# A two-pass projection, diagonal blocks placed by transfers, and own roots for the last two tiles in a two-layer graph network

## The chip, the cores and the metric

The kernel runs on the 8 cores of one Trainium2 chip. Each core computes one of the eight graphs of the batch, with no traffic between cores. The time is that of the slowest core, in microseconds (us) on the device. PE is TensorE (PEld its weight loads), DVE is VectorE, ACT is ScalarE, POOL is GpSimd, and SP is the queue that issues all transfers.

## The reference

```python
# layer 0, for one graph: x is 1024 x 256, adj is 1024 x 1024
deg = sum(adj, -1, keepdims=True)
agg = adj @ x / maximum(deg, 1e-6)
out = relu(concatenate([x, agg], 1) @ W.T)          # W is 256 x 512
x = layernorm(x + out)
# layer 1
Ah = adj + eye(1024);  dh = rsqrt(sum(Ah, -1))
out = relu((dh[:, None] * Ah * dh[None, :]) @ x @ kernel + bias)
x = layernorm(x + out)
```

Everything is float32. Each matrix that goes through TensorE is split into a rounded part (`_hi`) and the remainder (`_lo`), and a product is the sum of three matmuls: hi by hi, hi by lo and lo by hi.

## The kernel before, in words

The 1024 nodes of a graph are eight tiles of 128 rows, called 0 to 7; the 256 features are two halves f = 0, 1. The work of a core is one straight program for each engine, written out by hand, with semaphores between the engines. Its stages on TensorE:

1. **Warm-up.** Matmuls on a tile of ones (`keep_busy`, L576), 14 of them, while the first data travels.
2. **Projection** (`first_products` L581, loop L651). For tile t, both halves of the weights are multiplied at once: a bank of PSUM gets y[t] = x[t] W2' in columns 0 to 255 and x[t] W1' in columns 256 to 511, by six matmuls 512 columns wide (three for each f). That is 48 matmuls. The first two are issued as soon as half of w and tile 0 are there; then 10 filler matmuls; then the rest, tile by tile. xT comes in five transfers (`XT_GROUPS`), w in two (L167 to L171).
3. **Reading y.** For each tile ScalarE writes `y_hi` and copies x W1' into `x1` (`read_y`, L222), and VectorE writes `y_lo` (`lower_y`, L335).
4. **Splitting adj.** Eight transfers of 512 KB bring adj; ScalarE rounds each (`round_adj`, L228) and VectorE subtracts (`lower_adj`, L340).
5. **Aggregation** (`aggregate`, L611). For each tile 24 matmuls of 256 or 258 columns; the two extra columns are ones and give the degree. Bank t is overwritten. 192 matmuls.
6. **Residual, layer norm and roots of layer 0**, by pairs of tiles q = 0 to 3. On VectorE `residual0(q)` (L344) does the division, relu, residual and the statistics; ScalarE takes the square roots (`root0`, L232); `inverse_roots0(q)` (L373) turns them into 1/sqrt by five small dependent operations and the negated mean; ScalarE normalizes and writes the scaled `x1s_hi` (`norm0`, L237); `lower_x1s(q)` (L389) writes `x1s_lo`. VectorE's order is L503 to L512: three of the eight `lower_adj` come between or behind the first of these.
7. **Gather of layer 1** (`gather`, L623), in three pieces of 512, 256 and 256 nodes. For each source tile j it needs `x1s` of tile j and the diagonal block of adj with 1 added. Piece 0 takes six matmuls 512 columns wide for each j; the tiles 6 and 7 are awaited together (L670, L671), and their 12 matmuls come last.
8. **Projection of layer 1** (`project1`), second residual and layer norm, stores.

The diagonal blocks of A + I are made by GpSimd (L199 to L210): it adds the identity to block t of adj, waits until aggregation t is done with the plain block, and then writes the rounded value and the remainder straight into `a_hi` and `a_lo`. Ahead of block 1 it also computes `k_lo` (L202). All loads stand in SP's queue in the order of L167 to L179, with nothing to wait for; behind them are the stores.

Of the kernel before, what the change touches and what calls it, by code (L numbers as in the profile page):

```python
# [4 lines left out]
F32 = mybir.dt.float32  # L5
F32R = mybir.dt.float32r
# [12 lines left out]
XT_GROUPS = ((0, 1), (1, 2), (2, 4), (4, 6), (6, 8))  # L19
WARM = 14  # L20
FILL = 10
# [5 lines left out]
def gnn_two_layers(nc, adjT, x, xT_first, xT_pairs, w, k, bias, out, out_last):  # L27
# [7 lines left out]
    with ctx:  # L35
# [10 lines left out]
        diag = sb("adj_diag", [P, T, P])  # L46
        ident = sb("ident", [P, P])
        xt_raw = sb("xt_raw", [P, T, FT, P], F32, LINE)
        xt_hi = sb("xt_hi", [P, T, FT, P], F32R, LINE)
        xt_lo = sb("xt_lo", [P, T, FT, P], F32R, LINE)  # L50

        w_raw = sb("w_raw", [P, FT, 2 * F])
# [44 lines left out]
        w_loaded = [sem(f"w_loaded{f}") for f in range(FT)]  # L97
        xt_loaded = [sem(f"xt_loaded{g}") for g in range(len(XT_GROUPS))]
# [7 lines left out]
        xt_hi_dve, xt_hi_act, xt_lo_done = sem("xt_hi_dve"), sem("xt_hi_act"), sem("xt_lo_done")  # L106
        y_done, y_lo_done, xw1_out = sem("y_done"), sem("y_lo_done"), sem("xw1_out")
        adj_hi_done, adj_lo_done = sem("adj_hi_done"), sem("adj_lo_done")
# [41 lines left out]

        @block.sync
        def _(sp):
            def load_xt(g):
                t0, t1 = XT_GROUPS[g]
                source = xT_first[g] if g < 2 else xT_pairs[g - 2]
                sp.dma_start(xt_raw[:, t0:t1], source).then_inc(xt_loaded[g], 16)
# [7 lines left out]
            def load_w(f):  # L164
                sp.dma_start(w_raw[:, f], w[f]).then_inc(w_loaded[f], 16)
# [25 lines left out]
        def _(pool):  # L191
# [21 lines left out]
        def _(act):  # L213
# [3 lines left out]
            def round_xt(g):  # L217
                t0, t1 = XT_GROUPS[g]
                act.wait_ge(xt_loaded[g], 16)
                copy(xt_hi[:, t0:t1], xt_raw[:, t0:t1]).then_inc(xt_hi_act, 1)  # L220

            def read_y(t):  # L222

                act.wait_ge(y_done, t + 1)
                copy(y_hi[:, t, 0:F], banks[:, t, 0:F])
# [6 lines left out]
            def root0(q):  # L232
                act.wait_ge(var0_done, q + 1)
                nc.scalar.activation(s[:, 2 * q:2 * q + 2], v[:, 2 * q:2 * q + 2], ACT.Sqrt,
                                     scale=0.25).then_inc(root0_done, 1)

            def norm0(q):  # L237
                act.wait_ge(nb_done, q + 1)
                for t in (2 * q, 2 * q + 1):
                    nc.scalar.activation(x1[:, t], x1[:, t], ACT.Identity, scale=inv[:, t, 1:2],  # L240
                                         bias=nb[:, t:t + 1]).then_inc(x1_done, 1)
                for t in (2 * q, 2 * q + 1):
# [30 lines left out]
            for f in range(FT):  # L273
# [470 lines left out]
```

## Time and profile before

| | |
|---|---|
| time, median of 3 runs | 78.87 us (78.62 to 79.23) |
| time of the profiled execution | 79.3 us |
| span of the profiled execution, slowest core (core 2) | 77.5 us |
| spans of the 8 cores | 75.4 to 77.5 us |
| PE busy | 69.1 us (89%) |
| DVE busy | 55.1 us (71%) |
| ACT busy | 34.7 us (45%) |
| POOL busy | 16.1 us (21%) |

The time of an execution is 1.8 us above the span of its slowest core. Busy shares are averages over stages; which engine sets the pace changes along the span. A matmul's record lasts longer than its distance to the next one, since matmuls are pipelined: the pace of TensorE is read from start to start.

### The profile page before, as it was taken

The page shows a single profiled execution, that of the slowest core. Times are in us where ns is not written, and L with a number is a line of the kernel's source. Part 1 is how long each engine was busy: PE and PEld are TensorE (multiplying, and loading weights), DVE is VectorE, ACT ScalarE, POOL GpSimd, SP SyncE. Part 2 cuts the span into 40 slices and gives each one's busy share as a digit, 9 for nine tenths or more (in the row PEclk, how much of TensorE's full clock was granted, in tenths as well). Part 3 has the DMA queues.
Part 4 walks back from the last instruction along what each step waited for, and adds up shares of the span by engine and source line. Part 5 has one row for each costly group of instructions (what it writes and reads, how often), then busy time and mean ns, then how long its engine had stood idle before and what let it go on. Part 6 is the DMA issues. An engine that isn't in the chain of part 4 may idle for free.

```text
span 77.5 us, 1294 instructions; the slowest of 8 cores (75.4 to 77.5 us)
## 1 busy us (share of the span) xinstructions
PE 69.1 (89%) x456; PEld 64.0 (83%) x456; DVE 55.1 (71%) x175; ACT 34.7 (45%) x74; POOL 16.1 (21%) x32
## 2 busy tenths in 40 slices
PE   3969999999999999999999999989999999997000
PEld 3959888888999999999999887768999999996000
DVE  1055828399798999999999999123359973886960
ACT  6024648798984631631181451904101182417650
POOL 3000001000048059989962200000000000000000
PEclk9999999999999999999999999999999999999965
DMA  0969999999999100000000000000000012020303
GB/s 19 281 119 295 321 294 311 326 361 353 330 342 314 62 4 0 0 0 8 0 0 0 0 0 0 0 0 0 0 8 0 4 40 95 25 110 0 135 4 135
DMA packets 3462, 8.33 MB, mean 108 GB/s; under 512 B 384, under 2 KB 1024, under 8 KB 3456
## 3 DMA queue, kind: packets, MB, share of 16 engines
q1 hardware_dynamic: 3456, 8.26, 32.9%
q8 instruction: 3, 0.05, 0.3%
q14 instruction: 3, 0.02, 0.1%
HBM read 7.21 MB, written 1.05 MB: 107 GB/s over the span
## 4 chain that ended last, share of the span: by engine, by line
PE 52%; DVE 30%; issue 5%; DMA 5%; ACT 4%; SPq 0%; ACTq 0%
PE banks L566 52%; DVE x L361 5%; DMA xt_raw<-xT_first 5%; DVE x1s_lo L392 4%; DVE stats L365 3%; DVE adj_lo L320 3%; DVE rs_value L370 2%; DVE neg_mean_rstd L386 2%; ACT x L240 1%; DVE rs_sum L382 1%; DVE moments L368 1%; DVE u L404 1%; DVE rs_corr L379 1%; DVE rs_inverse L384 1%; DVE x L356 1%
## 5 line engine op out<-in xcount | busy, mean ns | idle before, releaser
L566 PE MATMUL banks<-y_hi,adj_hi 128*128 128x258 f32 x64 | 18.1, 283 | 0.0
L566 PE MATMUL banks<-y_hi,adj_lo 128*128 128x258 f32 x64 | 18.0, 281 | 0.0
L566 PE MATMUL banks<-y_lo,adj_hi 128*128 128x256 f32 x64 | 18.0, 281 | 0.0
L566 PE MATMUL banks<-adj_hi,x1s_hi 128*128 128x256 f32 (+1 forms) x48 | 15.4, 322 | 0.3 <-DVE x1s_lo L392 0.3
L566 PE MATMUL banks<-adj_hi,x1s_lo 128*128 128x256 f32 (+1 forms) x48 | 15.3, 319 | 0.0
L566 PE MATMUL banks<-adj_lo,x1s_hi 128*128 128x256 f32 (+1 forms) x48 | 15.3, 319 | 0.0
L566 PEld LDWEIGHTS banks<-y_lo,adj_hi 128*128 128x128 f32 x64 | 12.1, 189 | 0.0
L566 PEld LDWEIGHTS banks<-y_hi,adj_hi 128*128 128x128 f32 x64 | 12.1, 189 | 0.0
L566 PEld LDWEIGHTS banks<-y_hi,adj_lo 128*128 128x128 f32 x64 | 12.1, 189 | 0.0
L320 DVE TENSOR_TENSOR adj_lo<-adj_raw,adj_hi 128x1024 fp32r<-128x1024 f32 x8 | 9.7, 1232 | 1.0 <-ACT adj_hi L215 1.0
L566 PEld LDWEIGHTS banks<-adj_hi,x1s_hi 128*128 128x128 f32 x48 | 9.0, 188 | 1.4 <-DVE x1s_lo L392 0.7
L566 PEld LDWEIGHTS banks<-adj_hi,x1s_lo 128*128 128x128 f32 x48 | 9.0, 188 | 0.7
L566 PEld LDWEIGHTS banks<-adj_lo,x1s_hi 128*128 128x128 f32 x48 | 9.0, 188 | 0.7
L215 ACT ACTIVATE adj_hi<-adj_raw 128x1024 fp32r<-128x1024 f32 x8 | 8.3, 1068 | 1.4 <-DMA adj_raw<-adjT 1.3
L204 POOL TENSOR_TENSOR adj_diag<-adj_raw,ident 128x128 f32<-128x128 f32 x8 | 6.2, 769 | 10.0 <-DMA adj_raw<-adjT 10.0
L240 ACT ACTIVATE x<-x,neg_mean_rstd,rs_inverse 128x256 f32<-128x256 f32 x8 | 4.4, 594 | 7.4 <-DVE neg_mean_rstd L386 7.4
L566 PE MATMUL banks<-w_hi,xt_hi 128*128 128x512 f32 x16 | 6.8, 434 | 0.6 <-DVE xt_hi L483 0.6
L566 PE MATMUL banks<-warm 128*128 128x256 f32 x24 | 5.7, 422 | 1.2 <-DVE warm L479 1.2
L566 PE MATMUL banks<-w_hi,xt_lo 128*128 128x512 f32 x16 | 6.6, 420 | 0.0
L566 PEld LDWEIGHTS banks<-warm 128*128 128x128 f32 x24 | 5.4, 329 | 1.3 <-DVE warm L479 1.2
L404 DVE SCALAR_TENSOR_TENSOR u<-banks,rs_inverse,bias_sb 128x256 f32<-128x256 f32 x8 | 3.7, 478 | 3.6 <-PE banks L566 3.6
L207 POOL CAST adj_hi<-adj_diag 128x128 fp32r<-128x128 f32 x8 | 3.4, 423 | 12.8 <-PE banks L566 12.4
(71 smaller groups left out, 117.7 us busy)
## 6 DMA issues: line engine op xcount, KB each, us to landing
adj_raw<-adjT SPq DMA_DIRECT2D x8, 512.0 KB, 11.4
x_sb<-x SPq DMA_DIRECT2D x2, 512.0 KB, 14.1
xt_raw<-xT_pairs SPq DMA_DIRECT2D x3, 256.0 KB, 5.7
out<-x SPq DMA_DIRECT2D x3, 256.0 KB, 2.0
w_raw<-w SPq DMA_DIRECT2D x2, 256.0 KB, 3.6
xt_raw<-xT_first SPq DMA_DIRECT2D x2, 128.0 KB, 4.3
k_raw<-k SPq DMA_DIRECT2D x1, 256.0 KB, 17.0
out_last<-x SPq DMA_DIRECT2D x2, 128.0 KB, 1.7
```

What stands on the lines that cost most here:

```text
L204: nc.gpsimd.tensor_tensor(diag[:, t], raw[:, t, t], ident[:], ALU.add).then_inc(diag_sum, 1)
L207: nc.gpsimd.tensor_copy(a_hi[:, t, cols(t)], diag[:, t]).then_inc(diag_hi_done, 1)
L215: return nc.scalar.activation(o, i, ACT.Copy)
L240: nc.scalar.activation(x1[:, t], x1[:, t], ACT.Identity, scale=inv[:, t, 1:2], bias=nb[:, t:t + 1]).then_inc(x1_done, 1)
L320: return nc.vector.tensor_tensor(o, a, hi.bitcast(F32), ALU.subtract)
L361: nc.vector.scalar_tensor_tensor(x1[:, t], x1[:, t], 0.0, x_sb[:, t], ALU.max, ALU.add).then_inc(resid0_done, 1)
L365: nc.vector.bn_stats(stats[:, t], x1[:, t]).then_inc(stats0_done, 1)
L370: nc.vector.tensor_scalar(v[:, 2 * q:2 * q + 2, 1], moments[:, 2 * q:2 * q + 2, 1], LN_EPS, None, ALU.add).then_inc(var0_done, 1)
L386: nc.vector.scalar_tensor_tensor(nb[:, at], moments[:, at, 0], -1.0, inv[:, at, 1], ALU.mult, ALU.mult).then_inc(nb_done, 1)
L392: nc.vector.scalar_tensor_tensor(x1s_lo[:, t], x1[:, t], inv[:, t, 0:1], x1s_hi[:, t].bitcast(F32), ALU.mult, ALU.subtract).then_inc(x1s_l ...
L404: nc.vector.scalar_tensor_tensor(u1[:, t % 2], proj1_bank(t), inv[:, t, 0:1], bias_sb[:], ALU.mult, ALU.add).then_inc(u1_done, 1)
L566: return nc.tensor.matmul(o, stationary, moving, start=start, stop=stop)
```

## The change

- **w and xT.** The first transfer holds the half f = 0 of w and of the first two tiles of xT (384 KB). The others are xT tiles 2 and 3 for f = 0, tiles 4 to 7 for f = 0, the other half of w, and xT for f = 1 in two transfers of four tiles. The bytes in total are the same.
- **Projection in two passes.** All eight tiles are multiplied for f = 0 (24 matmuls, into eight banks), then all eight for f = 1 (24 more). The filler is gone and the warm-up is 24 matmuls. The rounding of xT tile 0 moves from VectorE to ScalarE, and that of adj tile 0 from ScalarE to VectorE.
- **Reading y.** `y_hi` signals by itself, so that `y_lo` no longer waits for the copy of x W1'; these copies (`read_xw1`) are spread between the `round_adj`, and `aggregate(t)` waits for them.
- **Diagonal.** GpSimd writes the rounded block and the remainder into two tiles of their own, as soon as adj tile t has landed; two transfers of 64 KB in SP's queue then place them once aggregation t is done, and the gather waits for these. `k_lo` is computed by VectorE, ahead of the last `lower_x1s`.
- **Roots.** The groups are (0,1), (2,3), (4,5), (6) and (7). Two small operations on the degree are done for a pair at once. The gather waits for tiles 6 and 7 one by one.

```diff
-XT_GROUPS = ((0, 1), (1, 2), (2, 4), (4, 6), (6, 8))
-WARM = 14
-FILL = 10
+XT_GROUPS = ((0, 0, 2), (0, 2, 4), (0, 4, 8), (1, 0, 4), (1, 4, 8))
+WARM = 24
+ROOT_GROUPS = ((0, 2), (2, 4), (4, 6), (6, 7), (7, 8))
...
-            load_w(0)
-            load_xt(0)
-            load_w(1)
-            for g in range(1, len(XT_GROUPS)):
-                load_xt(g)
+            sp.dma_start(head_raw[:], head).then_inc(head_loaded, 16)
+            load_xt(1)
+            load_xt(2)
+            sp.dma_start(w1_raw[:], w1).then_inc(w1_loaded, 16)
+            load_xt(3)
+            load_xt(4)
...
             sp.dma_start(bias_sb[:], bias).then_inc(bias_loaded, 16)
+            for t in range(T):
+                sp.wait_ge(diag_done, t + 1)
+                sp.wait_ge(agg_done, t + 1)
+                sp.dma_start(a_hi[:, t, cols(t)].bitcast(F32),
+                             diag_hi[:, t].bitcast(F32)).then_inc(diag_placed[t], 16)
+                sp.dma_start(a_lo[:, t, cols(t)].bitcast(F32),
+                             diag_lo[:, t].bitcast(F32)).then_inc(diag_placed[t], 16)
...
-                if t == 1:
-                    pool.wait_ge(k_hi_done, 1)
-                    nc.gpsimd.tensor_tensor(k_lo[:], k_raw[:], k_hi[:].bitcast(F32), ALU.subtract).then_inc(k_lo_done, 1)
...
-                pool.wait_ge(agg_done, t + 1)
-                nc.gpsimd.tensor_copy(a_hi[:, t, cols(t)], diag[:, t]).then_inc(diag_hi_done, 1)
+                nc.gpsimd.tensor_copy(diag_hi[:, t], diag[:, t]).then_inc(diag_hi_done, 1)
                 pool.wait_ge(diag_hi_done, t + 1)
-                nc.gpsimd.tensor_tensor(a_lo[:, t, cols(t)], diag[:, t], a_hi[:, t, cols(t)].bitcast(F32),
+                nc.gpsimd.tensor_tensor(diag_lo[:, t], diag[:, t], diag_hi[:, t].bitcast(F32),
...
-                copy(y_hi[:, t, 0:F], banks[:, t, 0:F])
+                copy(y_hi[:, t, 0:F], banks[:, t, 0:F]).then_inc(y_hi_done, 1)
+
+            def read_xw1(t):
+
+                act.wait_ge(y_lo_done, t + 1)
                 copy(x1[:, t], banks[:, t, F:2 * F]).then_inc(xw1_out, 1)
...
+            def first_half():
+
+                def part(t, left, right, start=False):
+                    return mm(banks[:, t], left[:, 0, t], right[:, 0], start=start)
...
+                for g in (1, 2):
+                    _, t0, t1 = XT_GROUPS[g]
+                    pe.wait_ge(xt_hi_done, g + 1)
+                    for t in range(t0, t1):
+                        part(t, xt_hi, w_hi, True)
+                        part(t, xt_hi, w_lo)
+                    pe.wait_ge(xt_lo_done, g + 1)
+                    for t in range(t0, t1):
+                        part(t, xt_lo, w_hi)
+
+            def second_half():
+
                 pe.wait_ge(w_lo_done, 2)
+                for g in (3, 4):
+                    _, t0, t1 = XT_GROUPS[g]
+                    pe.wait_ge(xt_lo_done, g + 1)
+                    for t in range(t0, t1):
+                        mm(banks[:, t], xt_hi[:, 1, t], w_hi[:, 1])
+                        mm(banks[:, t], xt_hi[:, 1, t], w_lo[:, 1])
+                        mm(banks[:, t], xt_lo[:, 1, t], w_hi[:, 1], stop=True).then_inc(y_done, 1)
...
             def aggregate(t):
-                pe.wait_ge(adj_hi_done, t + 1)
                 pe.wait_ge(adj_lo_done, t + 1)
+                pe.wait_ge(xw1_out, t + 1)
...
-            for j in range(T - 2):
+            for j in range(T - 1):
                 pe.wait_ge(x1s_lo_done, j + 1)
-                pe.wait_ge(diag_done, j + 1)
+                pe.wait_ge(diag_placed[j], 32)
                 for f in range(FT):
                     gather(0, f, j)
             pe.wait_ge(x1s_lo_done, T)
-            pe.wait_ge(diag_done, T)
+            pe.wait_ge(diag_placed[T - 1], 32)
             for f in range(FT):
-                for j in range(T - 2, T):
-                    gather(0, f, j)
+                gather(0, f, T - 1)
```

The order of the work on ScalarE between the last part of xT and the last part of adj, before (xT group 4 stands among these rows, L215 is the copy helper):

```order
L215 ACTIVATE xt_hi<-xt_raw 128x512 [waits xt_loaded4]
L215 ACTIVATE y_hi<-banks 128x256 [waits y_done]
L215 ACTIVATE x<-banks 128x256
...
L215 ACTIVATE adj_hi<-adj_raw 128x8x128 [waits adj_loaded2]
L215 ACTIVATE y_hi<-banks 128x256 [waits y_done]
L215 ACTIVATE x<-banks 128x256
L215 ACTIVATE y_hi<-banks 128x256 [waits y_done]
L215 ACTIVATE x<-banks 128x256
L215 ACTIVATE adj_hi<-adj_raw 128x8x128 [waits adj_loaded3]
L215 ACTIVATE adj_hi<-adj_raw 128x8x128 [waits adj_loaded4]
```

The same place on ScalarE in the changed kernel, from the reading of y[6] and y[7]:

```order
L232 ACTIVATE y_hi<-banks 128x256 [waits y_done] x2
L232 ACTIVATE adj_hi<-adj_raw 128x8x128 [waits adj_loaded2]
L232 ACTIVATE x<-banks 128x256 [waits y_lo_done] x2
L232 ACTIVATE adj_hi<-adj_raw 128x8x128 [waits adj_loaded3]
L232 ACTIVATE x<-banks 128x256 [waits y_lo_done] x4
L232 ACTIVATE adj_hi<-adj_raw 128x8x128 [waits adj_loaded4]
```

Before, three parts of adj were rounded ahead of y[7]; now the parts 2, 3 and 4 come behind it, with six of the copies of x W1' between them.

VectorE at the end of the layer, before, from the last `residual0` to the last `lower_x1s`:

```order
L356 SCALAR_TENSOR_TENSOR x<-banks,rdeg,x 128x256
L361 SCALAR_TENSOR_TENSOR x<-x,x_sb 128x256 [waits x_loaded1,sum0_done] x2
L365 BN_STATS stats<-x 128x6 [waits resid0_done] x2
L368 BN_AGGR moments<-stats 128x2 [waits stats0_done] x2
L370 TENSOR_SCALAR rs_value<-moments 128x2 [waits moments0_done]
L392 SCALAR_TENSOR_TENSOR x1s_lo<-x,rs_inverse,x1s_hi 128x256 [waits x1s_hi_done] x2
L377 RECIPROCAL rs_recip<-rs_root 128x4 [waits root0_done]
```

And in the changed kernel, for tile 7 alone:

```order
L396 SCALAR_TENSOR_TENSOR x<-banks,rdeg,x 128x256 [waits rdeg_done]
L401 SCALAR_TENSOR_TENSOR x<-x,x_sb 128x256 [waits x_loaded1,sum0_done]
L405 BN_STATS stats<-x 128x6 [waits resid0_done]
L408 BN_AGGR moments<-stats 128x2 [waits stats0_done]
L410 TENSOR_SCALAR rs_value<-moments 128x1 [waits moments0_done]
L431 SCALAR_TENSOR_TENSOR x1s_lo<-x,rs_inverse,x1s_hi 128x256 [waits x1s_hi_done]
L417 RECIPROCAL rs_recip<-rs_root 128x2 [waits root0_done]
L419 SCALAR_TENSOR_TENSOR rs_corr<-rs_value,rs_recip 128x2 [waits recip0_done]
L422 TENSOR_TENSOR rs_sum<-rs_root,rs_corr 128x2 [waits corr0_done]
L424 RECIPROCAL rs_inverse<-rs_sum 128x2 [waits rsum0_done]
L426 SCALAR_TENSOR_TENSOR neg_mean_rstd<-moments,rs_inverse 128x1 [waits inv0_done]
L357 TENSOR_TENSOR k_lo<-k_raw,k_hi 128x512 [waits k_hi_done]
L431 SCALAR_TENSOR_TENSOR x1s_lo<-x,rs_inverse,x1s_hi 128x256 [waits x1s_hi_done]
```

Such a run of rows stood once for each pair; now it stands three times for a pair and twice for a single tile, each step waiting for the one before it.

## Rows read from the trace of the kernel before

**Rows 1.** The page: the span, busy time, busy tenths in 40 slices.

```profile
span 77.5 us, 1294 instructions; the slowest of 8 cores (75.4 to 77.5 us)
PE 69.1 (89%) x456; PEld 64.0 (83%) x456; DVE 55.1 (71%) x175; ACT 34.7 (45%) x74; POOL 16.1 (21%) x32
...
DVE  1055828399798999999999999123359973886960
```

**Rows 2.** Spans and granted clock by core: three of the eight.

```profile
core 0: 76.0 us, clock 0.970
...
core 2: 77.5 us, clock 0.978
...
core 5: 76.5 us, clock 0.989
```

**Rows 3.** The chain that ended last: start us, us, what.

```profile
25.15 0.16 DVE deg_c L349
...
50.94 20.10 PE banks L566 x155
```

**Rows 4.** Timeline of core 2, PE from start to aggregation: start, us, engine, line, operation.

```profile
1.19 3.35 PE L566 MATMUL banks<-warm 128*128 128x256 f32 x14 [1.19 <-DVE warm L479]
5.13 0.77 PE L566 MATMUL banks<-w_hi,xt_hi 128*128 128x512 f32 x1 [0.59 <-DVE xt_hi L483]
...
8.26 0.63 PE L566 MATMUL banks<-w_hi,xt_hi 128*128 128x512 f32 x1
...
19.23 0.28 PE L566 MATMUL banks<-y_hi,adj_hi 128*128 128x258 f32 x1
```

**Rows 5.** Timeline of core 2: the first transfer of xT has landed.

```profile
4.70 0.29 DVE L483 CAST xt_hi<-xt_raw 128x256 fp32r<-128x256 f32 x1 [0.49 <-DMA xt_raw<-xT_first]
```

**Rows 6.** Timeline of core 0, PE: second product and start of aggregation.

```profile
7.36 0.50 PE L566 MATMUL banks<-w_hi,xt_hi 128*128 128x512 f32 x1
...
17.92 0.28 PE L566 MATMUL banks<-y_hi,adj_hi 128*128 128x258 f32 x1
```

**Rows 7.** Timeline of core 2 at the start of the gather, PE.

```profile
42.11 0.40 PE L566 MATMUL banks<-adj_hi,x1s_hi 128*128 128x512 f32 x1
```

**Rows 8.** Timeline of core 2, DVE at the last pair of layer 0.

```profile
43.62 0.15 DVE L349 TENSOR_SCALAR deg_c<-banks 128x1 f32<-128x1 f32 x1
...
46.67 0.87 DVE L392 SCALAR_TENSOR_TENSOR x1s_lo<-x,rs_inverse,x1s_hi 128x256 fp32r<-128x256 f32 x2
47.47 0.17 DVE L377 RECIPROCAL rs_recip<-rs_root 128x4 f32<-128x4 f32 x1
...
48.27 0.16 DVE L386 SCALAR_TENSOR_TENSOR neg_mean_rstd<-moments,rs_inverse 128x2 f32<-128x2 f32 x1
```

**Rows 9.** Groups by line: count | busy us, mean ns | idle before, releaser.

```profile
L320 DVE TENSOR_TENSOR adj_lo<-adj_raw,adj_hi 128x1024 fp32r<-128x1024 f32 x8 | 9.7, 1232 | 1.0 <-ACT adj_hi L215 1.0
...
L240 ACT ACTIVATE x<-x,neg_mean_rstd,rs_inverse 128x256 f32<-128x256 f32 x8 | 4.4, 594 | 7.4 <-DVE neg_mean_rstd L386 7.4
...
L244 ACT ACTIVATE x1s_hi<-x,rs_inverse 128x256 fp32r<-128x256 f32 x8 | 3.6, 494 | 0.0
```

**Rows 10.** Timeline of core 2, ACT around the reading of y and adj.

```profile
10.79 0.38 ACT L215 ACTIVATE y_hi<-banks 128x256 fp32r<-128x256 f32 x1 [1.39 <-PE banks L566]
...
11.07 0.38 ACT L215 ACTIVATE x<-banks 128x256 f32<-128x256 f32 x1
...
19.97 2.95 ACT L215 ACTIVATE adj_hi<-adj_raw 128x1024 fp32r<-128x1024 f32 x3
```

**Rows 11.** Timeline of core 2: VectorE beside GpSimd, where both work in SBUF.

```profile
21.07 3.59 DVE L320 TENSOR_TENSOR adj_lo<-adj_raw,adj_hi 128x1024 fp32r<-128x1024 f32 x3 [0.52 <-ACT adj_hi L215]
...
28.00 1.24 DVE L370 TENSOR_SCALAR rs_value<-moments 128x2 f32<-128x2 f32 x1
...
27.92 1.30 POOL L202 TENSOR_TENSOR k_lo<-k_raw,k_hi 128x512 fp32r<-128x512 f32 x1 [2.94 <-ACT k_hi L215]
```

**Rows 12.** DMA issues: size, median us from issue to landing.

```profile
out_last<-x SPq DMA_DIRECT2D x2, 128.0 KB, 1.7
```

More of the change, by code:

```diff
@@ L149, in moments1_count, with xt_group, xt_source @@
             return min(t + 1, T - 1)
+        def xt_group(tile, g):
+            f, t0, t1 = XT_GROUPS[g]
+            return tile[:, f, t0:t1]
+        def xt_source(g):
+            if g == 0:
+                return head_raw[:, 2 * F:2 * F + 2 * P].rearrange("p (t q) -> p t q", t=2)
+            return xt_group(xt_raw, g)
+        w_raw = [head_raw[:, 0:2 * F], w1_raw[:]]
         @block.sync
@@ L272, in _ @@
             nc.scalar.preload_act_table(ACT.Sqrt)
-            for f in range(FT):
-                act.wait_ge(w_loaded[f], 16)
-                copy(w_hi[:, f, 0:F], w_raw[:, f, 0:F]).then_inc(w2_hi_done, 1)
-            for g in range(1, len(XT_GROUPS)):
-                round_xt(g)
-                if g >= 3:
-                    read_y(g - 3)
-            read_y(2)
-            read_y(3)
-            for t in range(TH, T - 1):
-                round_adj(t - TH)
-                read_y(t)
-            read_y(T - 1)
-            for t in range(TH - 1, T):
+            round_w2(0)
+            round_xt(0)
+            round_xt(1)
+            round_xt(2)
+            round_w2(1)
+            round_xt(3)
+            round_xt(4)
+            round_y(0)
+            round_y(1)
+            read_xw1(0)
+            round_y(2)
+            round_adj(1)
+            round_y(3)
+            round_y(4)
+            round_y(5)
+            read_xw1(1)
+            round_y(6)
+            round_y(7)
+            round_adj(2)
+            read_xw1(2)
+            read_xw1(3)
+            round_adj(3)
+            read_xw1(4)
+            read_xw1(5)
+            read_xw1(6)
+            read_xw1(7)
+            for t in range(TH, T):
                 round_adj(t)
@@ L289, in _ @@
             copy(k_hi[:], k_raw[:]).then_inc(k_hi_done, 1)
-            for q in range(T // 2):
-                root0(q)
-                norm0(q)
+            for g in range(len(ROOT_GROUPS)):
+                root0(g)
+                norm0(g)
             for f in range(FT):
@@ L574, in project @@
                 return last
-            def keep_busy(n):
-                for _ in range(n):
-                    mm(banks[:, 7, 0:F], warm[:, 0:P], warm[:], start=True, stop=True)
-            def first_products():
-                def part(t, f, left, right, last=False):
-                    return mm(banks[:, t], left[:, t, f], right[:, f], start=f == 0 and left is xt_hi and right is w_hi,
-                              stop=last)
+            def first_half():
+                def part(t, left, right, start=False):
+                    return mm(banks[:, t], left[:, 0, t], right[:, 0], start=start)
@@ L587, in first_products @@
                 pe.wait_ge(w2_hi_done, 1)
                 pe.wait_ge(w1_hi_done, 1)
[L589 to L590 removed]
+                pe.wait_ge(xt_hi_done, 1)
+                for t in range(2):
+                    part(t, xt_hi, w_hi, True)
                 pe.wait_ge(xt_lo_done, 1)
[L592 to L596 removed]
@@ L609, in first_products @@
-                part(1, 1, xt_hi, w_lo, True).then_inc(y_done, 1)
+                for t in range(2):
+                    part(t, xt_lo, w_hi)
+                pe.wait_ge(w_lo_done, 1)
+                for t in range(2):
+                    part(t, xt_hi, w_lo)
[3 more added lines that the diff above has]
+                    for t in range(t0, t1):
+                        part(t, xt_hi, w_hi, True)
+                        part(t, xt_hi, w_lo)
+                    pe.wait_ge(xt_lo_done, g + 1)
+                    for t in range(t0, t1):
+                        part(t, xt_lo, w_hi)
@@ L648, in _ @@
             pe.wait_ge(warm_ready, 1)
-            keep_busy(WARM)
-            first_products()
-            for g, (t0, t1) in enumerate(XT_GROUPS):
-                for t in range(max(t0, 2), t1):
-                    pe.wait_ge(xt_lo_done, g + 1)
-                    for f in range(FT):
-                        mm(banks[:, t], xt_hi[:, t, f], w_hi[:, f], start=f == 0)
-                        mm(banks[:, t], xt_hi[:, t, f], w_lo[:, f])
-                        last = mm(banks[:, t], xt_lo[:, t, f], w_hi[:, f], stop=f == FT - 1)
-                    last.then_inc(y_done, 1)
+            for _ in range(WARM):
+                mm(banks[:, 7, 0:F], warm[:, 0:P], warm[:], start=True, stop=True)
+            first_half()
+            second_half()
             pe.wait_ge(ones_ready, 1)
```

223 lines of the change are left out of this document (114 added, 109 removed).

## The prediction

> **What bounds the kernel now.** The page comes first: TensorE is busy 89% of the span, and VectorE's row of slices reads 9 in most slices from the middle of the load stage to two thirds of the span [rows 1]. So two engines may set the pace. The chain of waits tells where each does: from 25.15 us it runs through VectorE, from the degree of tile 1 to the last `x1s_lo`, and from 50.94 it is TensorE again, without a gap, for 20.10 us [rows 3]. What follows TensorE's end (71.04) is a tail of 77.5 - 71.0 = 6.5 us, which the change does not touch. The spans of the cores come next: core 2 ended at 77.5, the seven others at 75.4 to 76.5 [rows 2]. The timelines of the start explain it. On core 2 TensorE sat idle 0.59 us behind the warm-up until its first product at 5.13, and its second product came at 8.26 [rows 4]; on core 0 it came at 7.36 [rows 6]. Aggregation then began at 19.23 and 17.92 [rows 4, 6]. The 46 products between took 10.97 us on core 2 and 10.56 on core 0, 0.23 each there; the 0.4 more is time at the lower clock. So the slowest core is the one that started late, and the start is worth 1.3 us on it and little on the others.
>
> I call the start of aggregation A. The sum is in three parts: A, from A to the end of piece 0 of the gather, and the rest, which keeps its length.
>
> **The start.** The warm-up had 14 matmuls in 3.35 us, 0.236 each [rows 4]; 24 of them from 1.19 end at 6.85. Is the data there by then? The first transfer has the 384 KB that had landed by 4.70 on core 2 [rows 5]. ScalarE then rounds 256 columns of w and 256 of xT, VectorE subtracts twice; at 0.3 to 0.7 us each everything for the first six products is ready by 6.6. I therefore let TensorE run without a gap from the warm-up. Two fixed facts change: no core waits for its first product, and the ten filler matmuls no longer stand between products. The later parts have slack: f = 1 is needed only 24 products behind, 5.5 us. So A = 6.85 + 48 x 0.23 = 17.9 on every core, against 19.23 and 17.92. If the clock rises within the warm-up, some of its matmuls take half the time and A falls to about 17.2; if it rises a microsecond into the products, A is 18.4.
>
> **From A to tile 7.** TensorE needs 42.11 - 19.23 = 22.9 us for aggregation [rows 4, 7] and 7 x 6 x 0.23 = 9.7 for the tiles 0 to 6 of piece 0: it could take up tile 7 at A + 32.6. VectorE decides whether it may.
>
> First ScalarE, since the parts 2, 3 and 4 of adj now come behind y[7]. From A: 0.2 for the last product to come out, 0.28 for y[7] (11.07 - 10.79), 6 copies of x W1' at 0.28, three parts of adj at 0.97 (2.95 for three) [rows 10]: A + 5.1. VectorE's subtraction of part 4 takes 1.2 [rows 9], so `residual0` begins at R = A + 6.3. Before it was 25.15 - 19.23 = 5.9 behind A: 0.4 worse, as ScalarE is ahead of VectorE here. Transfers are not late for this: they are issued in the same order and volume.
>
> Then VectorE alone. Clean prices come from the last pair, where GpSimd is silent [rows 8]: residual and statistics 43.62 to 46.67, 3.05, less 0.13 for two small operations merged, 2.9; `x1s_lo` of a pair 0.8; roots 47.47 to 48.43, 1.0; a part of adj 1.15. A single tile has half the wide work but the same chain of dependent steps: three wide operations and the statistics, about 2.2. The list to the last negated mean is 3 pairs (8.7), 2 singles (4.4), 5 roots (5.0), three parts of adj (3.45), seven `x1s_lo` (2.8): 24.4. `k_lo` (about 0.6 on VectorE) lies inside the next wait. ScalarE normalizes and scales one tile, 0.59 + 0.49 [rows 9], VectorE writes `x1s_lo` in 0.45, with hand-overs 0.2. So TensorE may start tile 7 at R + 26.1 = A + 32.4. Before, it was 50.94 - 25.15 = 25.8 behind R, but for two tiles.
>
> So three effects of the change nearly cancel. The fifth group of roots adds 1.0, and the singles 2 x 2.2 - 2.9 = 1.5. Against that, after the last `x1s_lo` only 6 products are left, not 12: 1.4 saved. And GpSimd no longer disturbs VectorE here: `rs_value` took 1.24 us while `k_lo` ran on GpSimd, ending with it [rows 11], against 0.2. By the clean prices the old list from 25.15 to 48.43 is 2.9 + 3 x 3.05 + 4 x 1.0 + 2 x 1.15 + 3 x 0.8 = 20.8, and it took 23.3: 2.5 us of excess on core 2. GpSimd's work is moved ahead of this, to the load stage; of the excess I keep 0.2, for the operations that still run just behind R.
>
> TensorE's A + 32.6 and VectorE's A + 32.4 to 32.6 meet: I take A + 32.8 with a short wait. Six products more give the end of piece 0 at A + 34.2 = 52.1. Before it was 50.94 + 12 x 0.23 = 53.7 on core 2. **Core 2 gains 1.6**, to 75.9; core 0, which TensorE bounds throughout, stays at 76.0.
>
> **The placed blocks.** SP's queue has 16 transfers of 64 KB more, all behind the loads, so no load is later. The stores are behind them, and the earliest store is far later than aggregation 7. The nearest row for a transfer is the 128 KB store, 1.7 us to landing [rows 12]. Block 7 is issued at A + 22.9, landed by A + 26; TensorE asks for it at A + 32.8. Lower bound 0, upper bound 0 too unless it takes over 6 us; I take 0. Rounding part 0 of adj on VectorE falls before y[0], when VectorE waits anyway: 0.
>
> **The sum.** All cores now start alike, so the slowest should be like core 5 or a little under it: it ended at 76.5 with A = 17.93 [rows 2]. I take 76.3. The profiled execution would go from 79.3 to 79.3 - (77.5 - 76.3) = **78.1**. That execution was 0.4 above the median of 78.87; if its late core is usual, the median falls less, and 78.1 is 1.0% under the median. A measurement here can tell about 1% from no change.
>
> **Rivals.**
>
> 1. *The late start was an accident of one execution.* The fastest run, 78.62, would put its slowest core at about 76.8. Then only 0.2 to 0.4 is to be had: 78.4 to 78.8. For it: seven of eight cores had no such loss. Against it: the runs lie within 0.6 us, which needs some late core in nearly each.
> 2. *The clock rises within the longer warm-up.* A = 17.2 on all cores. VectorE's chain hangs on A, so all shifts: 77.4. For it: without an idle gap the activity is unbroken from 1.19, and on core 2, which had the longest gap, the clock rose last. Against it: the 14 warm-up matmuls all ran at the lower level, and nothing in the trace shows a rise before 5.
> 3. *GpSimd blocks VectorE in the load stage, and the kernel gets slower.* The 24 small operations on the diagonal now run between the landing of adj part 0 and R, when VectorE does all `y_lo` and five parts of adj. In the trace the cost goes from next to nothing (three parts of adj in 3.59, where 3 x 1.15 + 0.1 is 3.55, with GpSimd active) to a full wait (`rs_value`, 1.0 too long) [rows 11]. About 15 of the 24 meet a busy VectorE; VectorE has some 1.3 us of waits for ScalarE to absorb them. At 0.05 each nothing is seen; from 0.1 each it decides; at 0.3 each R is 3.2 later, less the 1.2 that the start gives: 81. I take 80.0 for this case. The Trainium skill (SBUF — State Buffer, Who interferes with whom) speaks for it: the pair of ports shared by VectorE and GpSimd is an exclusive lock, and an operation with two SBUF inputs contends with a GpSimd one that reads SBUF, while one that reads PSUM and SBUF does not. By that rule every part of adj that meets a GpSimd operation waits it out, 0.3 to 0.5 us; the trace agrees for `rs_value`, less for the three parts of adj.
> 4. *Nothing of the start is gained*, since the first transfer, larger and alone, lands later than the two did. That needs a landing after 5.3; one microsecond later costs 0.5, and the time is 78.7 to 79.0. It goes with rival 1.
>
> **Chances.** My forecast (77.6 to 78.6, centre 78.1) has 0.50, rivals 1 and 4 together 0.21, rival 2 0.14, rival 3 0.15. The range goes from 77.3, just under rival 2, to 79.5, which leaves out most of rival 3. Faster by over 1% is under 78.08: half of my forecast less a little (0.28) and rival 2: 0.42. Slower by over 1% is over 79.66: 0.15. Within 1%: 0.43.
>
> **What would show it.** Right: the first product with no wait, near 6.8, on all cores; A between 17.2 and 18.3 on all; the spread of spans under 1 us; the degree of tile 0 read at A + 6.3; a wait of TensorE for `x1s_lo` ahead of tile 7 under 0.6 us and none before; the small operations of VectorE behind 28 us at 0.2 each. Wrong in the start if a gap or the lower clock lasts past 8 us; wrong in the middle if `residual0` starts later than A + 7 (rival 3, or ScalarE later than I count), or if the wait ahead of tile 7 is over 1 us. A wait for a placed block would refute my zero there.

## The result, and the profile after

The changed kernel took **84.42 us** (median of four runs, 84.4 to 84.68) against 79.05 (78.62 to 79.53) for the kernel before: a ratio of 1.071, 95% interval 1.065 to 1.077. The forecast was 78.1, with 77.3 to 79.5 as its range. The page of the profile after:

```profile
span 82.6 us, 1312 instructions; the slowest of 8 cores (81.4 to 82.6 us)
...
PE 75.0 (91%) x456; PEld 70.6 (85%) x456; DVE 55.5 (67%) x177; ACT 34.7 (42%) x75; POOL 13.9 (17%) x31
...
PE   4999999999999999999999999999999999998000
...
PEclk9999998888888888888888888888888888888855
```

TensorE has as many matmuls as before (456) and is busy 5.9 us longer than in [rows 1]. It has no idle slice before its end, and the row PEclk falls from 9 to 8 in the seventh slice and stays there. The chain and the list of TensorE's waits, both of core 0, say the same:

```profile
1.19 74.93 PE banks L617 x455
```
```profile
PE banks L617 <- DVE warm L518: 1.2, 1, 1.2
```

In [rows 3] the chain ran through VectorE from 25.15 to 50.94. Here it is TensorE from the first warm-up matmul to the last matmul, and TensorE waits for nothing but the warm-up tile. So the order of the work did what it should, and TensorE itself was slower. The list of cores (us, mean granted clock) and the windows of core 0 (busy time of each engine, granted clock, DMA share, GB/s) show how:

```profile
core 0: 82.6 us, clock 0.823
core 1: 82.6 us, clock 0.824
...
core 6: 81.4 us, clock 0.830
core 7: 82.1 us, clock 0.819
```
```profile
6.00:9.00 3.00, 3.00 (x14) 2.55 (x13) 1.62 (x4) 1.52 (x3) 0.00 (x0) 1.00 0.96 281
9.00:12.00 3.00, 3.00 (x14) 2.48 (x13) 2.21 (x4) 0.79 (x2) 0.55 (x1) 0.96 0.96 306
12.00:15.00 3.00, 3.00 (x13) 2.47 (x13) 0.89 (x4) 1.12 (x4) 2.43 (x7) 0.81 1.02 332
```

All eight cores end with a mean near 0.82, where [rows 2] had 0.97 to 0.99. The grant reads 1.00 of the upper level (2.4 GHz) until about 11 us and 0.81 of it from then on; TensorE is fully busy on both sides, and before the fall it did the products of the projection without a gap. In windows of 0.2 us the fall lies between 10.4 and 11.6 on the eight cores. (At the very start this row misleads: it reads 1.00 during the warm-up too, though the warm-up matmuls of core 0 stand 0.22 us apart, and the same matmul stands 0.12 apart at the upper level. There the pace of the matmuls tells the level.) The timeline of core 0 gives the price of the fall:

```profile
1.19 5.49 PE L617 MATMUL banks<-warm 128*128 128x256 f32 x24 [1.19 <-DVE warm L518]
6.48 0.87 PE L617 MATMUL banks<-w_hi,xt_hi 128*128 128x512 f32 x2
...
18.65 0.30 PE L617 MATMUL banks<-y_hi,adj_hi 128*128 128x258 f32 x1
...
44.25 0.43 PE L617 MATMUL banks<-adj_hi,x1s_hi 128*128 128x512 f32 x1
```

Aggregation takes 44.25 - 18.65 = 25.6 us, against 42.11 - 19.23 = 22.9 in [rows 4, 7].

The runs turned out to be of two kinds, and the difference is the subject of this case, so I count every execution of every comparison: those that "fell", in which a pair of cores or more has a mean clock near 0.82, and the others.

### The profile page after: what moved, and what is told of

It is laid out like the page before. It is cut to its first block, busy times and chain, and to the rows that moved or that the text cites. A ratio compares the mean times of both kernels' runs of the same rounds, so it can differ in the third digit from the quotient of the medians.

```text
span 82.6 us, 1312 instructions; the slowest of 8 cores (81.4 to 82.6 us)
## 1 busy us (share of the span) xinstructions
PE 75.0 (91%) x456; PEld 70.6 (85%) x456; DVE 55.5 (67%) x177; ACT 34.7 (42%) x75; POOL 13.9 (17%) x31
## 4 chain that ended last, share of the span: by engine, by line
PE 91%; DVE 4%; issue 1%; ACT 1%; ACTq 0%
PE banks L617 91%; DVE u L443 1%; DVE x L448 1%; ACT x L351 1%; DVE stats L453 1%; DVE rs_corr L507 0%; DVE warm L518 0%; DVE moments L457 0%; DVE rs_value L463 0%; DVE rstd L511 0%; DVE rs_recip L469 0%; DVE shift L495 0%; DVE x L498 0%; ACTq L350 0%
## 5 line engine op out<-in xcount | busy, mean ns | idle before, releaser
L617 PE MATMUL banks<-y_hi,adj_lo 128*128 128x258 f32 x64 | 19.5, 305 | 0.0
L617 PEld LDWEIGHTS banks<-y_hi,adj_hi 128*128 128x128 f32 x64 | 14.1, 220 | 0.0
L617 PEld LDWEIGHTS banks<-y_lo,adj_hi 128*128 128x128 f32 x64 | 14.0, 218 | 0.0
L617 PEld LDWEIGHTS banks<-y_hi,adj_lo 128*128 128x128 f32 x64 | 14.0, 218 | 0.0
L617 PEld LDWEIGHTS banks<-adj_hi,x1s_lo 128*128 128x128 f32 x48 | 10.6, 220 | 0.7
L617 PEld LDWEIGHTS banks<-adj_hi,x1s_hi 128*128 128x128 f32 x48 | 10.6, 220 | 0.7
L617 PEld LDWEIGHTS banks<-adj_lo,x1s_hi 128*128 128x128 f32 x48 | 10.5, 220 | 0.7
L357 DVE TENSOR_TENSOR gath_lo<-banks,gath_hi 128x256 fp32r<-128x256 f32 (+1 forms) x6 | 3.1, 509 | 6.3 <-ACT gath_hi L232 6.2
L232 ACT ACTIVATE gath_hi<-banks 128x256 fp32r<-128x256 f32 (+1 forms) x6 | 2.7, 456 | 8.9 <-PE banks L617 8.9
L617 PE MATMUL banks<-w_lo,xt_hi 128*128 128x512 f32 x16 | 6.4, 411 | 0.0
## 6 DMA issues: line engine op xcount, KB each, us to landing
adj_raw<-adjT SPq DMA_DIRECT2D x8, 512.0 KB, 11.6
```

The lines of the kernel that those rows point to most:

```text
L232: return nc.scalar.activation(o, i, ACT.Copy)
L357: return nc.vector.tensor_tensor(o, a, hi.bitcast(F32), ALU.subtract)
L617: return nc.tensor.matmul(o, stationary, moving, start=start, stop=stop)
```

## The experiments

**The unchanged kernel, again, on other chips.** Four more comparisons hold the changed kernel as it is. The first:

> The changed kernel as it is, beside the runs of the other kernels. So far, single executions with a clock of about 0.82 on at least two cores: 2 of 31 for the kernel before, 1 of 10 for its unbroken start, 0 of 10 for the old projection with the new rest, 3 of 10 for the two-pass projection alone, 7 of 11 for the changed kernel with 14 warm-up matmuls. Theory A, every part of the change that keeps TensorE and the engines beside it busier early on adds to the share of executions in which the clock falls: this kernel has the highest share of all, 8 of 10 or more, 83.5 to 84.7 us, and the few with full clock take 77.5 to 78.5. Theory B, the fall in all first executions was a matter of the chip or the hour: half or fewer of the executions fall, like the kernel with 14.

Measured: 77.35, 77.4 and 77.53 us, and two executions of 83.72 and 84.42 with cores 2, 3 and 2 to 5 near 0.82. The ratio without those is 0.976 (0.969 to 0.982): **at full clock the change makes the kernel 2.4% faster.** The slowest core's timeline in a profile at full clock, PE and then DVE:

```profile
1.19 5.49 PE L617 MATMUL banks<-warm 128*128 128x256 f32 x24 [1.19 <-DVE warm L518]
6.48 0.99 PE L617 MATMUL banks<-w_hi,xt_hi 128*128 128x512 f32 x2
...
17.78 0.28 PE L617 MATMUL banks<-y_hi,adj_hi 128*128 128x258 f32 x1
...
40.66 0.40 PE L617 MATMUL banks<-adj_hi,x1s_hi 128*128 128x512 f32 x1
```
```profile
24.17 0.15 DVE L389 TENSOR_SCALAR deg_c<-banks 128x2 f32<-128x2 f32 x1
...
49.20 0.49 DVE L431 SCALAR_TENSOR_TENSOR x1s_lo<-x,rs_inverse,x1s_hi 128x256 fp32r<-128x256 f32 x1 [0.62 <-ACT x1s_hi L268]
```

From the same 6.48, TensorE ends at 69.06 here and at 76.12 in the first profile: 7.06 us, of which 0.87 lie in the products, 25.60 - 22.88 = 2.7 in aggregation (44.25 - 18.65 against 40.66 - 17.78) and the last 3.5 behind it.

> The changed kernel, unchanged, to count how often its clock falls beside the three kernels below on the same chip, and to read its time where it does not. Theory 1 (the fall is a matter of how early the products stream on all cores): fast runs 77.3 to 77.6 us, and half or more of the executions with a pair of cores or more at 0.81, at 83.7 to 84.7 us. Rival (a matter of the chip on which it first ran): 77.3 to 77.6 us again, and a fall in at most one execution in ten, as for the kernel before.

On this chip all 7 executions fell (83.53 to 84.57), and the kernel before in none of 23. In the profiled one only four cores fell. One program in one execution:

```profile
core 0: 81.6 us, clock 0.827
core 1: 81.4 us, clock 0.827
core 2: 74.8 us, clock 0.970
core 3: 75.0 us, clock 0.972
```
The windows of core 0 at the fall:

```profile
9.00:9.40 0.40, 0.40 (x4) 0.32 (x3) 0.34 (x1) 0.02 (x1) 0.00 (x0) 1.00 0.85 317
9.40:9.80 0.40, 0.40 (x4) 0.32 (x3) 0.35 (x1) 0.33 (x1) 0.00 (x0) 0.97 1.03 369
9.80:10.20 0.40, 0.40 (x3) 0.36 (x2) 0.07 (x1) 0.30 (x1) 0.00 (x0) 0.81 0.87 236
```

Neither core 0 nor core 2 waits for anything but the warm-up tile, and they are 6.8 us apart: the clock carries the whole loss. Two more controls:

> The changed kernel, unchanged, on this chip, as the control: on two chips so far it fell in 2 of 5 and in 7 of 7 executions. Half or more of the executions at 83.5 to 84.7 us; an execution that keeps its clock at 77.3 to 77.6 us.

> The changed kernel, unchanged, beside it: so far 14 of 20 executions fell, from 1 of 4 to all of 7 by the chip. 83.5 to 84.7 us where it falls and 77.3 to 77.7 us where it does not.

One of 4 fell (83.95; the others 77.49 to 77.72, ratio 0.978, 0.972 to 0.983), and none of 6 (76.82 to 78.18). The ratio of the last, 0.971 (0.964 to 0.978), rests on the three fastest of the six; the means of all executions there, 77.70 and 79.62, give 0.976. Over the five comparisons the changed kernel fell in 4 of 4, 2 of 5, 7 of 7, 1 of 4 and 0 of 6 executions, **14 of 26**; the kernel before in **6 of 111**, at 85.3 to 86.1, and in 4 of the 80 that ran beside those 26. So the first result is neither the kernel's only time nor an accident: the change makes the fall far likelier, and the chip has a large part in it.

**Which part of the change?** Four kernels on one chip (the kernel before there: 79.3, 2 of 31 fell).

```diff
# e1: the changed kernel, with
-WARM = 24
+WARM = 14
# e2: the kernel before, with
-WARM = 14
-FILL = 10
+WARM = 24
+FILL = 8
```

> The changed kernel with 14 warm-up matmuls in place of 24, so that TensorE idles about 0.7 to 1 us between the warm-up (ends at 4.5) and its first product (5.5). Theory 1, the unbroken activity of TensorE from 1.19 us brings the clock of 0.81: here the granted clock stays at 1.00 until TensorE ends, as before the change, and the time falls to 78 to 79 us. Theory 2, it is the projection stage itself (its order of products in two passes, with the other engines' work beside it): the clock falls to 0.81 near 11 to 12 us again, and the time is 84 to 85.

Ratio 0.990 (0.984 to 0.996), 77.93 to 78.63; 7 of 11 fell, at 83.25 to 83.65.

> The kernel before with 24 warm-up matmuls in place of 14 and 8 fillers in place of 10: its order of products, but no gap of TensorE ahead of the first product. Theory 1 (unbroken activity): the clock falls to 0.81 between 10 and 15 us and the time is 84 to 85. Theory 2 (the projection stage of the change): the clock stays at 1.00 and the time is 78.5 to 80.

Ratio 1.004 (0.999 to 1.009); 1 of 10 fell. A warm-up without a gap behind it does not bring the falls on: without it they stay (7 of 11), and with it the kernel before hardly has them. These expectations took a kernel to fall always or never; what the runs show for each is a share.

```diff
 # e3: the changed kernel, with of before
-            for g in range(len(ROOT_GROUPS)):
+            for q in range(T // 2):
-                pe.wait_ge(diag_placed[j], 32)
+                pe.wait_ge(diag_done, j + 1)
 # e4: the kernel before, with the reverse of these lines
```

The third kernel has the loads, two passes and reading of y of the change, with the old diagonal blocks, `k_lo` on GpSimd and root pairs. The fourth is the reverse: start and projection of before, the rest of the change.

> The change's loads, warm-up, two-pass projection and reading of y alone; the diagonal (GpSimd, with k_lo) and the pairs of roots as before the change. Theories 1 and 2: the clock falls to 0.81 near 11.4 us, time 84 to 85.5. Theory 3, it is the work of GpSimd on the diagonal, which now begins at 11 us: the clock stays at 1.00, time 77.5 to 79.5.

> The loads, warm-up, projection and reading of y as before the change; the diagonal by transfers, k_lo on VectorE and the five groups of roots as changed. Theories 1 and 2: the clock stays at 1.00 and this part alone is worth 0 to -0.7 us (78.4 to 79.2), since six products less follow the last x1s_lo and GpSimd is out of VectorE's way, against one more group of roots. Theory 3 (GpSimd in the load stage): clock 0.81 from some point between 11 and 25 us and 83 to 85 us.

Two passes alone: ratio 1.006 (1.001 to 1.011), 3 of 10 fell. The rest alone: 0.996 (0.992 to 1.000), none of 10. On another chip the first of them with 14 warm-up matmuls:

> The two-pass projection with the old diagonal and the old pairs of roots, and with 14 warm-up matmuls, so that TensorE idles ahead of the first product. Theory A1 (the unbroken warm-up adds to the share): 0 to 2 falls in 10, against 3 in 10 with 24. Theory A2 (the warm-up is indifferent, the two passes alone do it): 3 or more in 10. Time with full clock 79.0 to 79.8 by either, since GpSimd still disturbs VectorE behind 25 us.

Ratio 1.009 (1.004 to 1.015), 4 of 11 fell. That makes 7 of 21, against 3 of 50 for the kernel before on these two chips: the falls come with the part of the change that holds the two-pass projection and its loads. At full clock neither half reaches the 0.976 that the whole change had in e5: they need each other. In e3, TensorE is early and then waits (slowest core; the other seven wait 1.3 to 1.4):

```profile
PE banks L597 <- DVE x1s_lo L424: 3.3, 3, 1.7
```
VectorE and GpSimd of that core, where the second should be taken off:

```profile
29.24 1.04 DVE L411 SCALAR_TENSOR_TENSOR rs_corr<-rs_value,rs_recip 128x4 f32<-128x4 f32 x1
```
```profile
28.97 1.29 POOL L212 TENSOR_TENSOR k_lo<-k_raw,k_hi 128x512 fp32r<-128x512 f32 x1 [7.60 <-ACT k_hi L225]
```

`rs_corr` took 0.20 with the work moved (e4), and ends here with GpSimd's `k_lo`, as `rs_value` did in [rows 11]. The new rest takes the chain off VectorE but has no earlier start to give it to.

**GpSimd's earlier writes** were the likeliest suspect, since they are new beside the load stage. In e7 each block waits for its aggregation again, and only the placing is by transfer:

```diff
                 sp.wait_ge(diag_done, t + 1)
-                sp.wait_ge(agg_done, t + 1)
...
                 pool.wait_ge(diag_sum, t + 1)
+                pool.wait_ge(agg_done, t + 1)
```

> The changed kernel with one wait more: GpSimd writes the rounded diagonal block and its remainder only once aggregation t is done, as before the change, so that 15 of its 24 operations leave the load stage; they are placed by transfers all the same. Theory C (the work of GpSimd in the load stage is what raises the share of executions with the low clock): at most 3 falls in 10, as for the two-pass projection alone, and at full clock 78.2 to 79.2, as GpSimd then disturbs VectorE later on. Theory D (GpSimd is indifferent, TensorE's own stream decides): as many falls as the changed kernel, 7 or more in 10.

Ratio 0.978 (0.971 to 0.985), 2 of 5 fell, as with the unchanged kernel beside it (2 of 5): five executions do not decide between the two theories. Two other things do. Kernels with the old diagonal fell too (e3 and e6, 7 of 21). And in the first profile the clock had fallen before GpSimd's first operation on a diagonal in all eight cores; here core 0, its window and then GpSimd:

```profile
11.20:11.40 0.20, 0.20 (x3) 0.16 (x2) 0.07 (x1) 0.00 (x0) 0.00 (x0) 0.93 1.29 287
```
```profile
11.45 0.88 POOL L222 TENSOR_TENSOR adj_diag<-adj_raw,ident 128x128 f32<-128x128 f32 x1 [9.93 <-DMA adj_raw<-adjT]
```

GpSimd is out.

**How early the products stream.** e8 has 14 warm-up matmuls, two products, ten fillers and then the rest.

```diff
                     part(t, xt_hi, w_hi, True)
+                for _ in range(FILL):
+                    mm(banks[:, 7, 0:F], warm[:, 0:P], warm[:], start=True, stop=True)
                 pe.wait_ge(xt_lo_done, 1)
```

> The changed kernel with a start like the one before: 14 warm-up matmuls, two products, 10 filler matmuls on ones, then the other 46 products in two passes. Theory D1 (how early all cores stream products at full clock decides): the filler delays that by about 1 us, to where the kernel before had it, and the falls go down to 0 to 2 in 10, at 78.3 to 79.3 us. Theory D2 (the order of the products in two passes decides): 5 or more in 10 fall.

None of 10 fell, at 79.02 to 79.72 (partly above the time expected), ratio 1.007 (1.003 to 1.012). Its loads and its order of products are those of the changed kernel, so neither brings on the falls without the early start. It was followed up on the chip on which the unchanged kernel fell in 7 of 7, which is the best place to see a difference:

```diff
# f2
-WARM = 24
+WARM = 34
# f3: with the two lines of e8 behind the first two products
-WARM = 24
+WARM = 14
+FILL = 5
# f4: WARM stays 24, and in the loop "for g in (1, 2):" stand
+FILL = 10
...
+                    if g == 2:
+                        for _ in range(FILL):
+                            mm(banks[:, 7, 0:F], warm[:, 0:P], warm[:], start=True, stop=True)
```

> The changed kernel with 34 warm-up matmuls instead of 24, so that its products, in the same unbroken row, begin at 6.6 to 7.6 us instead of 5.5 to 6.5, when every core's clock has been full for a while. Ten matmuls of 0.11 us at the full clock are 1.1 us: fast runs 78.4 to 78.7 us by every theory. Theory 1 (an early start of the products): at most one execution in ten falls, as in the kernel whose ten filler matmuls stood after the first two products. Theory 2 (the length of the unbroken row of full-rate work, whatever is in it): falls as often as the unchanged one, or more often.

> The changed kernel with 14 warm-up matmuls, its first two products, then 5 fillers (the earlier run had 10 and fell in none of 10 executions, at 79.0 to 79.7 us). Five fillers less are 0.55 us where the start does not wait for data: 78.5 to 79.1 us. Theory 1: falls in between, one to four executions in ten. Theory 2 (the first products being apart from the row is what helps): none again.

> The changed kernel with 24 warm-up matmuls as it is, its first products as early as in it, and 10 fillers of a constant tile between the second and the third group of products, at about 8.5 to 9.6 us, after the clock has risen and before the stretch in which it fell. 1.1 us more: fast runs 78.4 to 78.7 us. Theory 1 (the early start alone): falls as often as the unchanged one. Theory 2 (the unbroken row of products that follows the rise): a fall in at most one execution in ten.

| kernel, one chip | unbroken products from (us, over the cores of the profile) | fell |
|---|---|---|
| changed | 5.4 to 6.5 | 7 of 7 |
| f4, broken by fillers at 8.5 to 10.5 | 5.7 to 6.5 | 6 of 6 (85.17 to 86.16) |
| f3, 5 fillers | 6.0 to 7.6 | 9 of 14 |
| f2, 34 warm-up | 6.8 to 7.8 | 2 of 12 |
| before | 7.2 to 8.3 (chip of the first profile) | 0 of 23 |

In f4 the fillers are a pause from real products, and core 0 still fell right behind it:

```profile
9.12 1.36 PE L618 MATMUL banks<-warm 128*128 128x256 f32 x10
...
10.78 0.41 PE L618 MATMUL banks<-w_hi,xt_hi 128*128 128x512 f32 x1
11.02 0.43 PE L618 MATMUL banks<-w_lo,xt_hi 128*128 128x512 f32 x1
```

A pause behind the first products does not help; ten more constant matmuls ahead of them do (2 of 12 against 7 of 7). f3 fell more often than the one to four in ten expected. The start alone does not order all five, though: on five of f3's eight cores the row began at 7.3 to 7.6, hardly before f2's, but those cores were still at the lower of the two levels then (0.43 us a product, against 0.23), and f2's were at the upper one on all. That the early projection carries the falls is shown; which feature of its first microseconds does is not. Nor has any run the old order of products with an early start, so whether the order matters beside the start is open. f2 and f3 without a fall stand at 1.005 (1.000 to 1.010) and 1.000 (0.995 to 1.005): in time, protection costs what the early start brings. For f2 the ten matmuls are not all of that cost: its slowest spans (76.2 to 76.9) are still under the 77.5 (median) of the kernel before on this chip, but its time lies 2.0 to 3.3 above the span where 1.8 is usual; why, stays open.

**What the early products multiply.** g1 keeps all of TensorE's instructions and puts ones in place of the first pass's operands; its projection is therefore left without the half f = 0.

```diff
-                    return mm(banks[:, t], left[:, 0, t], right[:, 0], start=start)
+                    out3 = banks[:, t].rearrange("p (a f) -> p a f", a=2)
+                    return mm(out3, y_hi[:, 6, 0:P], y_hi[:, 6:8, 0:F], start=start)
```

> The changed kernel with the same instructions in the same places, but the 24 products of the first pass over the projection multiply a tile of ones by ones instead of the parts of xT and w (so the projection's numbers are not the reference's). Theory A (the numbers multiplied matter, by the current that they draw): at most one execution in ten falls, and the time is that of the changed kernel at full clock, 77.3 to 77.8 us. Theory B (only how early and how closely the engine is fed matters): falls as often as the unchanged kernel beside it, at 83.5 to 84.7 us.

> The changed kernel whose first 24 products multiply ones by ones, again (its projection is not the reference's). Theory A (the numbers matter): 77.3 to 77.8 us and no fall, whatever the control beside it does. Theory B (only the engine's being fed matters): it falls as often as the control, at 83.5 to 84.7 us.

(`y_hi[:, 6:8]` is filled with ones first.) None of 6 and none of 6 fell (77.31 to 78.41, 77.52 to 78.08). But the unchanged kernel beside them fell in 1 of 4 and 0 of 6: these chips hardly showed the fall, and the question stays open.

**The two that had never fallen**, again on another chip (the kernel before there: 79.7, 3 of 23 fell):

> The changed kernel with 14 warm-up matmuls, two products and ten fillers, again, on another chip: it fell in none of 10 executions, at 79.0 to 79.7 us. If the later start protects it on any chip: at most one fall in ten and 79.0 to 79.7 us. If its ten clean executions were the chip's: falls as in the control, perhaps less often, as the one with five fillers did (9 of 14).

> The kernel before with its own projection and start, and with the diagonal blocks by transfers, the reading of k on VectorE and the five groups of roots, again: 78.3 to 79.1 us without a fall in 10 executions, 0.4% under the kernel before. If the early projection alone carries the falls: at most one in ten, and a ratio of 0.99 to 1.0.

e8's kernel: 1 of 10 (at 87.35), ratio 1.002 (0.999 to 1.006). The old projection with the new rest: 3 of 12, at 85.3 to 86.0, ratio 0.993 (0.989 to 0.998); that is more than the one in ten expected, but the kernel before had 3 of 23 there, which so few executions do not tell apart. With the earlier ten it is 3 of 22. It is the one version that was under the kernel before twice, by 0.4 and 0.7% (the first with an interval that ends at 1.000), without falls at the changed kernel's rate. The changed kernel is faster where the clock stays (by 2 to 3%) and slower by 5 to 7% where it does not, so none of these beats both.

## Why the prediction was wrong

**The step that failed is "the start", and with it every TensorE price behind it**: "A = 6.85 + 48 x 0.23", 22.9 for aggregation, 0.23 a product in piece 0, all read at the full clock of [rows 2, 4, 7] and carried to a kernel whose TensorE would stream real products one to two microseconds earlier. I asked when the clock rises and never whether it stays. In their place the first profile shows a granted clock of 0.81 from about 11 us on, aggregation in 25.6 us, and TensorE's end 7.06 us later than at full clock; 14 of 26 executions fell in this way. No rival had a fall of the clock; rival 3 said "slower", to 80.0, but by another mechanism: its direction came out by luck.

The Trainium skill (TensorE: Matmul & The Clock Gate, Part 1, the peak-current limiter) says that with three cores of a die on dense matmuls, the whole die is held at 13/16 of full clock, and that all-core matmul work is best budgeted at it. The level agrees (0.81). By that rule both kernels would have run at it; here the kernel before kept 0.97 to 0.99 in 105 of 111 executions, and the falls took the cores by pairs (0 and 1, 2 and 3, 4 and 5, 6 and 7), from one pair alone to all four, where the page has a whole die. A rival in which the clock falls would have given 77.5 + 7.1 = 84.6, by e5 at full clock and the 7.06 us measured above; before the result no row had that price.

What the runs at full clock say of the other steps, by the slowest core of e5 above:

- **Start without a gap.** Right. First product at 6.48 on that core and 5.65 to 6.48 on all, no wait. A = 17.78; forecast 17.9, but by two errors that nearly cancel. The warm-up was priced at 0.236 a matmul, the length of the row over its number, where they stand 0.22 apart: 6.48, not 6.85. And the 48 products took 11.3, not 11.0, as the first two ran at the lower level (0.41 each). The cores do not start alike either: A is 16.55 to 17.78, partly below the 17.2 to 18.3 of the forecast.
- **Rival 2, clock rise in the warm-up.** It came true on most cores: 24 warm-up matmuls took 5.49 on the slowest, 4.72 on core 0, whose aggregation began at 16.65. That core's span fell from 76.0 [rows 2] to 74.5; "core 0 stays at 76.0" missed. The 77.4 that I gave this rival is near what the kernel takes at full clock (medians 77.40, 77.69 and 77.84 on three chips), but two of the three lie in the band of my forecast, and the slowest core, which sets the time, was one of the two whose clock rose behind the warm-up: the time does not tell the two apart.
- **ScalarE, R = A + 6.3.** 24.17 - 17.78 = 6.4. In the first profile, 25.26 - 18.65 = 6.6.
- **VectorE's list, tile 7 at A + 32.4.** Last `x1s_lo` ends at 49.69, A + 31.9; on core 0, 49.05 - 16.65 = 32.4. TensorE, at A + 32.6 by its own work, does not wait. The short wait I took did not come.
- **Placed blocks at 0.** Right: no wait for one in any profile; they land 1.8 us behind their issue (`adj_hi<-adj_diag_hi`, 64 KB), against 1.7 in [rows 12].
- **Rival 1 (late start an accident).** It did not hold at full clock: the slowest core of the kernel before had a median span of 77.3 to 77.9 us on five chips, so 77.5 was usual.
- **The sum, "like core 5".** Core 5, with nearly the same A as before (17.93 and 17.78), ended 0.9 earlier, at 75.6 and not at 76.3. The term too much in it is a wait for `x1s_lo` that the core had in the trace of before:

```profile
PE banks L566 <- DVE x1s_lo L392: 0.5, 1, 0.5
```

- **Reading of the rows.** The product at 8.26 and 7.36 [rows 4, 6] is the third, not the second; the 46 products counted from there are right.
- **Rival 3, GpSimd blocks VectorE.** It was small. A part of adj takes 1.29 in the mean in e5 against 1.23 [rows 9]. It is mostly GpSimd that waits. VectorE, then GpSimd, same core:

```profile
22.87 1.37 DVE L357 TENSOR_TENSOR adj_lo<-adj_raw,adj_hi 128x1024 fp32r<-128x1024 f32 x1 [0.82 <-ACT adj_hi L232]
```
```profile
12.58 0.29 POOL L224 CAST adj_diag_hi<-adj_diag 128x128 fp32r<-128x128 f32 x1
...
23.23 1.17 POOL L224 CAST adj_diag_hi<-adj_diag 128x128 fp32r<-128x128 f32 x1
```

The cast takes 0.29 alone and 1.17 beside `adj_lo`, ending with it. The Trainium skill (SBUF — State Buffer, Who interferes with whom) has the two engines' shared ports as an exclusive lock; the trace agrees: the operation that began first went through, and the other ended with it (`adj_lo` at 22.87, 1.37 long where other parts take 1.21, ahead of the cast at 23.23, and in e3 `k_lo` at 28.97 ahead of `rs_corr` at 29.24). The step of rival 3 by which every part of adj waits out the GpSimd operation that it meets took the wrong side: mostly the part of adj had begun first. And `rs_value` [rows 11] reads one tile of SBUF, so it is no instance of the two inputs that the prediction names; `rs_corr` is one.

## What to carry to other kernels

An earlier start of real products on TensorE is not free: before pricing work at the granted clock of the trace, ask whether the change lets all cores stream real work earlier, and keep a rival in which the clock falls and stays down. Run such a kernel on several chips and count executions by granted clock, since one chip's four runs can say 7% slower and the next one's 3% faster. Where the engine named by the chain changes from VectorE to TensorE, read the list of its waits: if it is empty and the time is longer with the same matmuls, look at the granted clock next, and at the pace of one kind of matmul in both traces.

## What the hardware showed that was not expected

- The clock fell once, between 9.6 and 11.6 us in the three profiles with a fall, and stayed at 0.81 of 2.4 GHz; on core 0 of the first profile until TensorE's work ended, 65 us later.
- It cost less than the ratio of clocks: aggregation 25.6 us against 22.9, 12% more where 1/0.81 is 23%. At the lower level of 1.2 GHz matmuls of 256 columns stand 0.214 apart (fillers of core 2 in the trace of before); half of that would be 0.107, but at the upper level they stand 0.119 apart, so the clock alone does not set their pace there. At 0.81 they stand 25.6 / 192 = 0.133 apart, and 0.107 / 0.81 is 0.132: there it does.
- The fall takes cores by pairs (0 and 1, 2 and 3, 4 and 5, 6 and 7): in no execution did one core of a pair fall without the other. A pair that falls need not draw in the other pair of its die: in f1 cores 0 and 1 had 0.827 and cores 2 and 3 had 0.97.
- Its share went with the chip: the same program fell in 7 of 7 executions on one and in none of 6 on another.
- What in the early stream brings it on (the numbers, the loads beside it, the order of products, the cores starting together) was not settled.
